# LSTM with residual: the order of the first loads, the bias product and the first input products are rearranged

## The edit

- The loads of all of the first eight steps of `x`, of the bias and of `h0` are issued ahead of the weights, half on each of two queues; the later chunks of `x` are issued only when the last tile of `Wh` has landed.
- The bias is spread over a bank by one float32 product with a 4-row stationary operand in place of four products with 32 columns each. The zero products that only keep TensorE going are cut from five groups to one.
- The first eight steps of `x` are transposed straight from the ring; steps 0 to 3 are cast and split two at a time.
- Each `Wx` tile is multiplied with steps 0 to 3 as soon as it is split (`first_tiles`); step 4 follows in `first_step`.
- On ScalarE the two last quarters of the last `Wh` tile's cast go behind the gates of step 0, and the four negations go from (before step 0, before step 0, step 0, step 1) to (step 0, step 0, step 1, step 1).

```diff
 TURNED = (P_S1, P_A22)
 NEGATED = tuple((n, k) for n in TURNED for k in range(2))
-NEGATE_AT = (-1, -1, 0, 1)
+NEGATE_AT = (0, 0, 1, 1)
 CAST_AT = (1, 2, 3, 4, 5, 6, 7, 8)
 REST_AT = ((2, 2), (3, 3), (4, 4), (5, 5), (6, 6), (7, 7), (8, 8), (9, 10))
 BIAS_AT = 0
...
             for j in range(J // 2):
                 load_first(sp, j)
+            for j in range(J // 2):
+                load_second(sp, j)
             for n in range(2 * J):
                 if n in HALVED:
                     for gates, done in enumerate((w_half_loaded[n], w_loaded[n])):
                         cols = half_columns(gates)
                         sp.dma_start(w_raw[:, n, cols], w_v[n][:, cols]).then_inc(done, 16)
-                    if n == 0:
-                        for j in range(J):
-                            load_second(sp, j)
                 else:
                     sp.dma_start(w_raw[:, n, :], w_v[n]).then_inc(w_loaded[n], 16)
+            sp.wait_ge(w_loaded[2 * J - 1], 16)
             for c in range(1, SLOTS):
                 sp.wait_ge(x_loaded, c * X_DMA)
                 load_x(c, c * CHUNK)
...
             def spread_bias(*steps):
                 for t in steps:
-                    for j in range(J):
-                        mm = nc.tensor.matmul(plain_bank(t)[j * N:(j + 1) * N, :], spread[:, j * N:(j + 1) * N],
-                                              bias_rows[:, :], start=False, stop=False, skip_group_check=True)
+                    mm = nc.tensor.matmul(plain_bank(t)[:, :], spread[0:J, :], bias_rows[:, :],
+                                          start=False, stop=False, skip_group_check=True)
                 return mm
-
-            def plain_hi(t, k):
-                for w in (xw_hi, xw_lo):
-                    plain_add(plain_bank(t), xp_hi, (0, 1), w, t, k)
-
-            def plain_lo(t):
-                for k in range(J):
-                    plain_add(plain_bank(t), xp_lo, (0, 1), xw_hi, t, k)
             def plain_passes(first, last):
...
                         nc.tensor.matmul(s1t1_sum[j * N:(j + 1) * N, :], zeros[:, 0:N], zeros[:, :],
                                          start=True, stop=True)
+            def first_tiles():
+
+                pe.wait_ge(xp_ready, GROUP)
+                for half, n in enumerate((W_B11, W_B12)):
+                    pe.wait_ge(xw_hi_ready[n], 1)
+                    for t in range(GROUP):
+                        plain_add(plain_bank(t), xp_hi, (half,), xw_hi, t, 0)
+                        plain_add(plain_bank(t), xp_lo, (half,), xw_hi, t, 0)
+                    if half == 0:
+                        spread_bias(3)
+                for half, n in enumerate((W_B11, W_B12)):
+                    pe.wait_ge(xw_lo_ready[n], 1)
+                    for t in range(GROUP):
+                        plain_add(plain_bank(t), xp_hi, (half,), xw_lo, t, 0)
+                for k in range(1, J):
+                    left, right = ((W_B11, W_B12), (W_B21, W_B22))[k // 2]
+                    pe.wait_ge(xw_hi_ready[left], k % 2 + 1)
+                    pe.wait_ge(xw_hi_ready[right], k % 2 + 1)
+                    for t in range(GROUP):
+                        plain_add(plain_bank(t), xp_hi, (0, 1), xw_hi, t, k)
+                        plain_add(plain_bank(t), xp_lo, (0, 1), xw_hi, t, k)
+                    pe.wait_ge(xw_lo_ready[left], k % 2 + 1)
+                    pe.wait_ge(xw_lo_ready[right], k % 2 + 1)
+                    for t in range(GROUP):
+                        plain_add(plain_bank(t), xp_hi, (0, 1), xw_lo, t, k)
+
             def first_step():
                 bank = plain_bank(0)
-                pe.wait_ge(xp_ready, 1)
-                for k in range(J):
-                    for half in range(2):
-                        n = ((W_B11, W_B12), (W_B21, W_B22))[k // 2][half]
-                        pe.wait_ge(xw_hi_ready[n], k % 2 + 1)
-                        plain_add(bank, xp_hi, (half,), xw_hi, 0, k)
-                        plain_add(bank, xp_lo, (half,), xw_hi, 0, k)
-                        if k == 0 and half == 1:
-                            keep_going()
-                        pe.wait_ge(xw_lo_ready[n], k % 2 + 1)
-                        plain_add(bank, xp_hi, (half,), xw_lo, 0, k)
-                    if k == 0:
-                        spread_bias(2, 3, 4)
-                        pe.wait_ge(bias_ready, 1)
-                        pe.wait_ge(xp_hi_ready, AHEAD)
-                    for t in range(1, AHEAD):
-                        plain_hi(t, k)
-                    if k == 0:
-                        keep_going()
-                pe.wait_ge(xp_ready, AHEAD)
-                for t in range(1, AHEAD):
-                    plain_lo(t)
+                pe.wait_ge(bias_ready, 1)
+                plain_passes(-PASSES, -J)
                 pe.wait_ge(hT_lo_ready, 1)
                 for k in range(J - 1):
                     pe.wait_ge(hw_hi_ready, (k + 1) * GATES)
...
                     if k < J - 2:
                         pe.wait_ge(hw_lo_ready, k + 1)
                         recur_add(bank, hT_hi, hw_lo, k)
+                    if k == 0:
+                        plain_passes(-J, 0)
                 pe.wait_ge(h0T_last_ready, 1)
                 last = w_raw[:, 2 * J - 1, :].rearrange("p (g j f) -> p j g f", g=GATES, j=J)
...
             def second_step():
                 bank = plain_bank(1)
-                pe.wait_ge(hw_hi_ready, J * GATES)
                 for two in range(2):
                     pe.wait_ge(hT_hi_ready[two], 2 - two)
                     for k in range(2 * two, 2 * two + 2):
+                        pe.wait_ge(hw_hi_ready, (k + 1) * GATES)
                         for w in (hw_hi, hw_lo)[:1 if k == J - 1 else 2]:
                             recur_add(bank, hT_hi, w, k)
                 pe.wait_ge(hT_lo_ready, 2)
...
             pe.wait_ge(zeros_ready, 1)
             for bank in (plain_even, plain_odd, plain_more, *even, *odd):
-                mm = nc.tensor.matmul(bank[:, :], zeros[:, 0:P], zeros[:, :], start=True, stop=True)
-            mm.then_inc(banks_open, 1)
-            for _ in range(WARM):
-                keep_going()
-            pe.wait_ge(spread_ready, J)
+                nc.tensor.matmul(bank[:, :], zeros[:, 0:P], zeros[:, :], start=True, stop=True)
+            keep_going()
+            pe.wait_ge(spread_ready, 1)
             pe.wait_ge(bias_loaded, 16)
-            spread_bias(0, 1).then_inc(bias_spread, 1)
-            keep_going()
+            spread_bias(GROUP).then_inc(bias_spread, 1)
+            spread_bias(0, 1, 2)
+            first_tiles()
             for t in range(PLAIN):
                 step(t, t % BODY, BODY, t // BODY, PLAIN - t)
             pe.wait_ge(xw_lo_ready[P_A22], 2)
...
                 nc.scalar.activation(xp_hi[:, t % X_SLOTS, :, :].rearrange("p (h k) e -> p h (k e)", h=2),
                                      x_blocks[:, t // GROUP % 2, t // 2 % 2, first:first + 5:4, :],
                                      ACT.Copy).then_inc(xp_hi_ready, 1)
+
+            def cast_two(odd):
+
+                act.wait_ge(x_blocks_ready, 1 + odd)
+                first = (A11, A21)[odd]
+                slots = xp_hi[:, :GROUP, :, :].rearrange("p (q s) (h k) e -> p s q h (k e)", s=2, h=2)
+                nc.scalar.activation(slots[:, odd, :, :, :], x_blocks[:, 0, :, first:first + 5:4, :],
+                                     ACT.Copy).then_inc(xp_hi_ready, 2)
             def cast_early(group, pair):
                 act.wait_ge(x_blocks_ready, blocks_count(group, 5))
...
                     act.wait_ge(c_ready[two], now)
                     nc.scalar.activation(half_of(tanh_c[:, :], two), half_of(c_state[:, :], two),
                                          ACT.Tanh).then_inc(tanh_c_ready[two], 1)
+                if plain_steps == PLAIN:
+                    split_h_hi(J - 1, range(GATES // 2, GATES))
                 if plain_steps > BANKS:
                     act.wait_ge(o_ready, t + 1)
                     seed_plain(t + BANKS)
...
                          xw_hi[:, n, k, :, :].rearrange("p j (g f) -> p g j f", g=2),
                          -WSCALE if n in TURNED else WSCALE).then_inc(xw_hi_ready[n], 1)
-            def split_h_hi(k):
+            def split_h_hi(k, gates=range(GATES)):
                 src = w_raw[:, J + k, :].rearrange("p (g j f) -> p g j f", g=GATES, j=J)
                 dst = hw_hi[:, k, :, :].rearrange("p j (g f) -> p g j f", g=GATES)
-                for g in range(GATES):
+                for g in gates:
                     if J + k in HALVED and g < GATES // 2:
                         act.wait_ge(w_half_loaded[J + k], 16)
                     else:
...
             for j in range(J // 2, J):
                 load_first(act, j)
-            act.wait_ge(bias_cleared, 1)
-            act.dma_start(bias_rows[::N, :].rearrange("j (g f) -> j g f", g=GATES),
```

(87 more changed lines are left out.)

## The program it belongs to

```python
xW = jnp.einsum('ntd,dk->tnk', x, Wx) + b
def step(carry, xw_t):
    prev_h, prev_c = carry
    a = xw_t + prev_h @ Wh
    i = jax.nn.sigmoid(a[:, :Hdim])
    f = jax.nn.sigmoid(a[:, Hdim:2 * Hdim])
    o = jax.nn.sigmoid(a[:, 2 * Hdim:3 * Hdim])
    g = jnp.tanh(a[:, 3 * Hdim:])
    next_c = f * prev_c + i * g
    next_h = o * jnp.tanh(next_c)
    return (next_h, next_c), next_h
_, hs = jax.lax.scan(step, (h0, c0), xW)      # c0 = 0, 512 steps
return x + jnp.transpose(hs, (1, 0, 2))
```

## Where the time went without the edit

| what | value |
|---|---|
| time, median of 3 (lowest to highest) | 2531.12 us (2530.39 to 2532.99) |
| span of the profiled execution (no other time is on record for it) | 2529.7 us |
| TensorE busy over the span | 2518.7 us (100%) |
| VectorE, ScalarE busy | 1983.8 us (78%), 1245.9 us (49%) |
| TensorE busy, from 0 to 30, from 30 to 85, from 85 to 2500 us | 28.30 of 30, 52.60 of 55, 2415.00 of 2415 |
| granted TensorE clock | 1.00 |
| later chunks of `x` (12 loads of 128 KB) | issued from 11.07 to 45.26 us |
| DMA that adds one weight block to another (8 of 512 KB) | 6.5 us from issue to landing, median |

### Its profile

One profiled execution on the slowest core, in us unless ns is written; L12 is line 12 of the kernel. 1 busy time (PEld: TensorE's weight loads), 2 busy tenths in 40 slices (PEclk: granted clock), 3 DMA queues, 4 the chain that ended last, 5 costly groups with the idle time before them and its releaser, 6 DMA issues.

```text
span 2529.7 us, 156039 instructions
## 1 busy us (share of the span) xinstructions
PE 2518.7 (100%) x67311; PEld 1800.0 (71%) x67311; DVE 1983.8 (78%) x8610; ACT 1245.9 (49%) x5271; POOL 7.3 (0%) x12
## 2 busy tenths in 40 slices
PE   9999999999999999999999999999999999999998
PEld 4677777777777777777777777777777777777776
DVE  8877777777777777777777777777777777777776
ACT  7544444444444444444444444444444444444444
POOL 1000000000000000000000000000000000000000
PEclk9999999999999999999999999999999999999999
DMA  8100101101011011010110100101101011011000
GB/s 236 35 25 25 33 17 33 33 17 33 20 29 33 17 33 27 22 33 17 33 33 17 33 25 25 33 17 33 33 17 33 21 29 33 17 33 27 22 17 18
DMA packets 142166, 80.16 MB, mean 32 GB/s; under 512 B 8620, under 2 KB 139836, under 8 KB 141372
## 3 DMA queue, kind: packets, MB, share of 16 engines
q1 hardware_dynamic: 140548, 75.40, 11.3%
q0 software_dynamic: 1152, 4.19, 0.9%
q10 hardware_dynamic: 440, 0.20, 0.0%
HBM read 42.02 MB, written 33.55 MB: 30 GB/s over the span
## 4 chain that ended last, share of the span: by engine, by line
PE 97%; DVE 1%; DMA 1%; SPq 0%; ACT 0%; issue 0%; DVEq 0%
PE odd L338 26%; PE even L344 26%; PE odd L344 26%; PE even L338 13%; PE s1t_sum L338 6%; DMA w_raw<-in_L_cond_Wh_dram 1%; PE plain_even L344 0%; DVE xw_lo L858 0%; DVE c_state L776 0%; DVE f_c L766 0%; PE even L357 0%; DVE hT_hi L715 0%; DVE i_g L771 0%; PE plain_more L344 0%; PE plain_odd L344 0%; SPq L310 0%
## 5 line engine op out<-in xcount | busy, mean ns | idle before, releaser
L766 DVE TENSOR_TENSOR f_c<-i_f,c_state 128x64 f32<-128x64 f32 x1024 | 232.6, 227 | 443.8 <-ACT i_f L604 443.8
L604 ACT ACTIVATE i_f<-odd 128x128 f32<-128x128 f32 x504 | 145.4, 295 | 535.9 <-PE odd L344 535.9
L344 PE MATMUL even<-hw_hi,hT_hi 128*32 128x512 f16 x4060 | 394.9, 379 | 1.0 <-DVE hT_hi L715 1.0
L344 PE MATMUL even<-hw_lo,hT_hi 128*32 128x512 f16 x4060 | 394.9, 379 | 0.0
L344 PE MATMUL odd<-hw_hi,hT_hi 128*32 128x512 f16 x4032 | 392.1, 379 | 1.2 <-DVE hT_hi L715 1.2
L338 PE MATMUL odd<-xw_hi,xT_hi 128*32 128x256 f16 x8000 | 391.7, 273 | 1.2 <-ACT odd L549 1.2
L344 PE MATMUL odd<-hw_lo,hT_hi 128*32 128x512 f16 x4032 | 392.1, 379 | 0.0
L338 PE MATMUL odd<-xw_lo,xT_hi 128*32 128x256 f16 x8000 | 391.8, 273 | 0.0
L338 PE MATMUL odd<-xw_hi,xT_lo 128*32 128x256 f16 x8000 | 391.7, 273 | 0.0
L604 ACT ACTIVATE i_f<-even 128x128 f32<-128x128 f32 x508 | 146.3, 295 | 425.5 <-PE even L344 425.5
L614 ACT ACTIVATE tanh_c<-c_state 128x64 f32<-128x64 f32 x1024 | 277.7, 271 | 102.0 <-DVE c_state L776 38.6
(11 more groups left out here) (147 smaller groups left out, 4094.5 us busy)
## 6 DMA issues: line engine op xcount, KB each, us to landing
x_ring<-in_x_dram SPq DMA_DIRECT2D x252, 128.0 KB, 2.8
out_dram<-x_ring SPq DMA_DIRECT2D x252, 128.0 KB
w_raw<-w_raw POOLq DMA_DIRECT2D x8, 512.0 KB, 6.5
w_raw<-in_L_cond_Wx_dram SPq DMA_DIRECT2D x3, 1024.0 KB, 10.3
w_raw<-in_L_cond_Wh_dram SPq DMA_DIRECT2D x3, 1024.0 KB, 16.3
w_raw<-in_L_cond_Wx_dram SPq DMA_DIRECT2D x2, 512.0 KB, 5.6
w_raw<-in_L_cond_Wh_dram SPq DMA_DIRECT2D x2, 512.0 KB, 21.1
x_ring<-in_x_dram SPq DMA_DIRECT2D x6, 64.0 KB, 5.0
```

Source lines behind the costliest of these rows:

```text
L344: mm = nc.tensor.matmul(bank[j * N:(j + 1) * N, :], hT[:, k * N:(k + 1) * N], w[:, k, j, :], start=False, stop=False, skip_group_check=True)
L604: nc.scalar.activation(i_f_half, bank_half, ACT.Sigmoid, scale=UNSCALE).then_inc(if_ready[two], 1)
L766: nc.vector.tensor_tensor(half_of(f_c[:, :], two), half_of(i_f[:, P:2 * P], two), half_of(c_state[:, :], two), ALU.mult)
```

## Expected

The serial recurrence was taken to bound the kernel, so only the start could move. 2531.1 - 2.7 gained + 2.5 given back = 2530.9, put at 2530.4 us as the gain might be somewhat larger; range 2527.4 to 2532.8.

## Timing with the edit

Run time stayed within half a per cent, up by 0.21%.

| | before | after |
|---|---|---|
| time, median (lowest to highest), 13 runs each | 2531.20 us (2530.35 to 2533.14) | 2536.85 us (2535.62 to 2538.94) |
| ratio, with its 95% interval | | 1.0021 (1.0014 to 1.0029) |
| span of the profiled execution | 2529.7 us | 2535.4 us |
| gates of step 0 begin on ScalarE | 31.16 us | 34.48 us |
| the same, step 1 | 36.00 us | 40.48 us |

The change made the kernel 5.65 us slower (2536.85 - 2531.20). The starts of the gates place the loss: 3.32 us at step 0, 4.48 at step 1, 5.59 at step 2. From step 12 to step 507 the changed kernel is 5.41 us late, the same to 0.02 us at all the steps compared; the last four steps add 0.3.

The account below looks back on a forecast made before the run.

Parts of the forecast that it names:

- The later chunks of `x` kept the last weight tile back by about 3 us: At the start, later x chunks shared the DMA engines with Wh; keeping one out brings the last tile about 3 us earlier.
- TensorE, just behind the tiles, lets the gates begin at about 28.5 us, 2.7 us gained: At step 0, TensorE's passes end just behind the tiles and probably hold the gates to about 28.5 us: 2.7 us gained.
- Steps 1 and 2 give back 2.5 us, through late negations and an accumulating DMA: Step 1's gates about 1.2 us late; then step 1's added negation and cast waiting for an accumulating DMA, about 1.3 more.
- the sum of the casts and the negation less the free time: Step 0's ScalarE program gains 1.15 us casts, 1.04 negation; 0.94 was free before step 1's gates: about 1.2 us late.
- Later steps keep their pace: In the steps after the first ones, the serial recurrence should run at its pace from before the change.
- No change within 0.2%, 2527.4 to 2532.8 us: Whole kernel: 2530.4 us predicted, range 2527.4 to 2532.8; chances 0.95 within 0.2%, 0.03 faster, 0.02 slower.

## Review

### Why the prediction was wrong

The main cause: the gates of step 0 came 3.3 us later (34.48 us against 31.16) where 2.7 us earlier was forecast, because the first products were held up in two ways side by side, neither of which was in the sum. One: ScalarE casts `h0` ahead of the second `Wx` tile and waited 7.31 us for it, until 17.14 us. Two: TensorE ran at 1.2 GHz until 20.2 us in the profiled execution. Each is about as long as the other and hides it: the second tile's casts were through at 19.3 us, and TensorE came to that tile at 20.0. With the place of `h0` alone undone the kernel took 2534.87 us (2.0 less than the change); with the bias product alone undone TensorE kept 2.4 GHz at the start, then idled 7.32 us behind the wait for `h0`, and the kernel took 2542.04 us; with both undone the gates came at 30.74 us, 0.42 us earlier than before the change, and the kernel took 2534.68 us. The rest of the loss, 2.24 us, comes in steps 1 and 2 (5.56 us late at step 3).

Step by step:

- *The later chunks of `x` kept the last weight tile back by about 3 us.* It came out so in the changed kernel, though no run put these chunks back alone: the queue that waits for that tile went on at 27.08 us, and before the change the tile landed at 30.07. In the kernels with parts undone it went on at 27.7 to 28.8 us.
- *TensorE, just behind the tiles, lets the gates begin at about 28.5 us, 2.7 us gained.* This is the step that failed: the gates began at 34.48 us. It had no term for a wait of the engines that feed TensorE, nor for TensorE's clock. `h0`, 64 KB, was issued at 3.17 us and read at 17.14; TensorE became the chain from its first product to its last, at half its clock until 20.2 us. Even with both undone the gates came 2.24 us later than the 28.5 forecast: TensorE then waited 2.08 us for the parts of the weights that VectorE splits off, and VectorE was busy 19.70 of the 20 us from 10 to 30 us.
- *The bias product.* The sum had no term for it. With one product a bank from a four-row operand, four banks occupied TensorE from 5.70 to 12.82 us and the fifth from 14.65 to 16.65, at 1056 to 1217 ns for each of the two halves in which the trace records a product. The clock is what differs: with the place of `h0` undone, the four-row products ended at a granted clock of 0.50 from 10 to 15 us, and the old ones, four products of 32 columns from 128 rows, at 1.00. The executions bear it out: the mean granted clock was 0.996 to 0.998 in 34 of the 40 executions with the four-row products, and 0.999 or 1.000 in all 20 with the old ones and `h0` undone (with the old ones and `h0` in front, where TensorE idled 7.32 us, it was 0.997 or 0.998). A second group of zero products ahead of the bias didn't prevent the fall. The Trainium skill, in "TensorE: Matmul & The Clock Gate", "Part 1: The HAM clock gate", says that the clock has these two levels, 1.2 and 2.4 GHz, and starts at the lower; the trace agrees, with 1056 and 587 ns for the same product and 0.22 and 0.11 us for the same pass.
- *Steps 1 and 2 give back 2.5 us, through late negations and an accumulating DMA.* Right in size: 2.24 us (5.56 at step 3 less 3.32 at step 0). Right in mechanism for step 2: with the negations put back, on top of `h0` and the bias, step 2 lost nothing, against 1.36 us. For step 1 the sum of the casts and the negation less the free time fits (1.2 us forecast, 1.16 measured), but no run shows the shares: with the negation gone the step still lost 1.16 us, as ScalarE then waited 1.02 us for the `x` chunk that is now loaded later, a wait that the changed kernel does not have.
- *Later steps keep their pace.* Right from step 12 to step 507, where the offset is the same within 0.02 us; the last four steps add 0.3.
- *No change within 0.2%, 2527.4 to 2532.8 us.* Wrong: 2536.85 us. With 3.3 us lost in place of 2.7 gained the same sum would have given 2531.1 + 3.3 + 2.5 = 2536.9.

With all three undone (`h0`, the bias product, the place of the negations) the kernel took 2533.36 us. What is left of the change was late by 1.04 us at step 12 and lost 1.3 us more in the last four steps. In that kernel the last weight tile landed by 28.83 us, 1.24 us earlier than before the change, and yet the gates of step 0 were 0.09 us late: ahead of its last products TensorE waited 0.31 us for VectorE's and 0.77 us for ScalarE's share of the `Wh` casts. So the other order of the loads paid nothing even there: those casts took up what the DMA gave, and ScalarE's wait for the later `x` cost 1.02 us in step 1, while the accumulating DMAs ran beside its load.

Why `h0` takes 14 us to land isn't settled. The Trainium skill, in "DMA: Bandwidth & Descriptors", "Queues, rings and completion order", says that a DMA engine takes turns between its queues packet by packet, by which a small load would wait between packets of the weights on the other queue; no run here shows the turns. Sharing the engines is not enough of a reason: the four 64 KB loads of `x` on the same queue, issued from 0.76 to 3.13 us, landed in 2.8 us (median). The load of `h0` takes its rows in another order, and no run changed that.

### What to carry to other kernels

A load that is issued ahead of large ones on another queue need not land ahead of them (`h0` took 14 us, the loads of `x` before it 2.8): place its first use by the landing seen in a trace, and put nothing that others need behind that use on an engine that runs its program in order. When a change takes the DMA off the chain, add up the engine that comes next from its first instruction on, at the clock that its rows show there. Where one undone part buys nothing, undo two together before either is called harmless.

### What the runs showed of the hardware that had not been expected

- Products with a four-row float32 operand, 1.7 us a bank at the low level, were accompanied by the fall of TensorE's clock from 2.4 to 1.2 GHz though the engine never paused (granted clock 0.83, then 0.50); with 128 rows and 32 columns it stayed at 1.00. Whether the four rows or the 128 columns matter wasn't tried.
- The moment of the rise varies: in the changed kernel TensorE came to 2.4 GHz only at 20.2 us, while with `h0` back, and the same instructions on TensorE ahead of the bias, it first came there near 5.3 us.
- The kernels with the old bias product lose 1.3 to 1.8 us at step 508, where the loop over the steps ends. TensorE idles there without a wait that the profile shows (here with `h0` and the bias product undone):

```profile
2511.99 1.05 PE L343 MATMUL even<-hw_hi,hT_lo 128*32 128x512 f16 x16 [1.13 <-issue]
```

In the changed kernel the end costs 0.3 us, and in the kernel before no such idling stands there. The cause wasn't tried.
